# Half slots of an expert layer: the order of the W1 and W2 splits on ScalarE and VectorE

## The edit

Only half slots change. On ACT the rounding of the next slot's W1 and that of the slot's own W2 change places. On DVE the subtraction for W1 moves between the two pairs of sums, and that for W2 to the end of the slot. Full slots keep their order.

```diff
@@ ACT, slot(u)
-                w2h(version(u))
+                if half(u):
+                    w1h(version(u) + 1)
+                else:
+                    w2h(version(u))
                 act.wait_ge(s_bias, u - FIRST + 1)
                 silu(u, (0, 1), b1_now[:, par, :])
-                w1h(version(u) + 1)
+                if half(u):
+                    w2h(version(u))
+                else:
+                    w1h(version(u) + 1)
                 silu(u, (2, 3), b1_now[:, par, :])
@@ DVE, slot(u)
                 give(u - 2)
                 if half(u):
                     sums(u, (0, 1))
-                w2l(version(u))
-                if half(u):
+                    w1l(version(u) + 1)
                     sums(u, (2, 3))
-                h1h(u)
-                h1l(u, 0)
-                w1l(version(u) + 1)
-                xl(u + 1)
-                h1l(u, 1)
+                    h1h(u)
+                    h1l(u, 0)
+                    xl(u + 1)
+                    h1l(u, 1)
+                    w2l(version(u))
+                else:
+                    w2l(version(u))
+                    h1h(u)
+                    h1l(u, 0)
+                    w1l(version(u) + 1)
+                    xl(u + 1)
+                    h1l(u, 1)
```

## The program it belongs to

```python
def ffn(x, Wr1, br1, Wr2, br2, Ws1, bs1, Ws2, bs2, We1, be1, We2, be2):   # 2048 tokens of 256, I = 1024, E = 8, K = 2
    logits = relu(x @ Wr1 + br1) @ Wr2 + br2
    tg, ti = top_k(softmax(logits), K)
    tg = softmax(tg / K)
    out = silu(x @ Ws1 + bs1) @ Ws2 + bs2
    for e in range(E):
        h = silu(x @ We1[e] + be1[e]) @ We2[e] + be2[e]
        out = out + sum(tg * (ti == e), -1)[:, None] * h
    return out
```

## The kernel as it stood

| what | us |
|---|---|
| time, median of 3 runs | 461.12 (460.84 to 462.58) |
| the profiled execution's own time | 460.53 |
| its span | 458.7 |
| TensorE busy in the span | 435.8 (95%) |
| DVE busy | 369.8 (81%) |
| ACT busy | 310.1 (68%) |
| from 165 to 410 us, the slots: TensorE busy of 245 us | 241.2 |
| the same for DVE | 219.0 |
| the same for ACT | 193.8 |

### One profiled run, no edit

How to read it: one execution, slowest core, us unless ns; L and a number is a source line. 1 busy time by engine, 2 the same in 40 slices (tenths; PEclk the granted TensorE clock), 3 DMA queues, 4 the chain that set the end, 5 groups by cost and what they waited for, 6 DMA issues and landing times.

```text
span 458.7 us, 9107 instructions
## 1 busy us (share of the span) xinstructions
PE 435.8 (95%) x3445; PEld 393.4 (86%) x3445; DVE 369.8 (81%) x524; ACT 310.1 (68%) x577; POOL 189.9 (41%) x124
## 2 busy tenths in 40 slices
PE   8898979989999799999999999999999999999995
PEld 4775637447899799999999999999999999999995
DVE  4863974773689699799989979998997999885997
ACT  7763142554944668687977868797786879786475
POOL 3021899760000315583554556365485634231000
PEclk9999999989999899999999999999999999999999
DMA  8616601111000777577768858876785877203805
GB/s 285 223 51 193 250 4 46 46 46 47 1 1 2 293 275 251 193 269 275 271 219 249 302 181 266 286 268 220 239 299 189 271 280 249 104 35 106 274 2 183
DMA packets 28225, 83.08 MB, mean 181 GB/s; under 512 B 3525, under 2 KB 18446, under 8 KB 21398
## 3 DMA queue, kind: packets, MB, share of 16 engines
q1 hardware_dynamic: 24006, 71.49, 45.4%
q0 software_dynamic: 3744, 10.23, 6.0%
q10 hardware_dynamic: 432, 0.79, 0.5%
HBM read 72.78 MB, written 9.31 MB: 179 GB/s over the span
## 4 chain that ended last, share of the span: by engine, by line
PE 61%; DVE 8%; issue 2%; DMA 2%; ACT 1%; POOL 0%; DVEq 0%; POOLq 0%
PE psum L1197 29%; PE psum L1182 24%; PE psum L1175 4%; PE psum L1177 2%; PE psum L1211 2%; DMA xs<-rows_d,sources 2%; DVE odd L1429 1%; DVE h_lo L1309 1%; DVE scratch L1292 0%; DVE w L1269 0%; ACT h_hi L1085 0%; DVE odd L1426 0%; DVE odd L1423 0%; DVE x_split L1284 0%; POOL xs L1021 0%
## 5 line engine op out<-in xcount | busy, mean ns | idle before, releaser
L1021 POOL DMA_INDIRECT xs<-rows_d,sources x39 | 66.9, 1715 | 82.6 <-PE psum L1211 42.3
L1028 POOL DMA_INDIRECT ys_d<-y,places x39 | 65.9, 1691 | 83.7 <-DVE y L1325 77.0
L1197 PE MATMUL psum<-w,h_hi 128*128 128x256 f32 x464 | 83.7, 284 | 3.1 <-DVE h_lo L1309 3.1
L1182 PE MATMUL psum<-x_split,w 128*128 128x256 f32 x576 | 71.4, 283 | 3.6 <-issue 2.3
L1197 PEld LDWEIGHTS psum<-w,h_hi 128*128 128x128 f32 x464 | 71.4, 191 | 3.5 <-issue 3.5
L1309 DVE TENSOR_TENSOR h_lo<-scratch,h_hi 128x1024 fp32r<-128x1024 f32 (+1 forms) x64 | 68.3, 1072 | 7.5 <-ACT h_hi L1085 5.9
L1182 PEld LDWEIGHTS psum<-x_split,w 128*128 128x128 f32 x576 | 69.2, 188 | 5.2 <-issue 3.0
L1197 PE MATMUL psum<-w,h_lo 128*128 128x256 f32 x232 | 65.0, 280 | 0.0
L1197 PE MATMUL psum<-w_hi,h_hi 128*128 128x256 f32 x208 | 59.8, 287 | 0.0
L1197 PE MATMUL psum<-w_hi,h_lo 128*128 128x256 f32 x208 | 58.8, 283 | 0.0
L1197 PE MATMUL psum<-w_lo,h_hi 128*128 128x256 f32 x208 | 58.8, 283 | 0.0
(11 more groups left out here) (219 smaller groups left out, 914.8 us busy)
## 6 DMA issues: line engine op xcount, KB each, us to landing
raw<-in_W_dram SPq DMA_DIRECT2D x28, 1024.0 KB, 5.2
odd<-in_W_dram SPq DMA_DIRECT2D x24, 1024.0 KB, 5.2
image<-in_x_dram SPq DMA_DIRECT2D x6, 768.0 KB, 7.2
rows_d<-hrow SPq DMA_DIRECT2D x4, 512.0 KB, 2.9
raw<-ys_d SPq DMA_DIRECT2D x8, 256.0 KB, 4.7
odd<-ys_d SPq DMA_DIRECT2D x8, 256.0 KB, 6.5
image<-in_x_dram SPq DMA_DIRECT2D x4, 384.0 KB, 6.9
b_rows<-in_b_dram SPq DMA_DIRECT2D x1, 1152.0 KB
```

The source lines that it names most:

```text
L1021: pool.indirect_dma_start(xs[:, u % 2, j, :], None, rows_d, bass.IndirectOffsetOnAxis(ap=sources[:, tile:tile + 1].bitcast(U32), axis=0)). ...
L1028: pool.indirect_dma_start(ys_d, bass.IndirectOffsetOnAxis(ap=places[:, tile:tile + 1].bitcast(U32), axis=0), y[:, u % 2, j, :], None).then ...
L1182: mm = pe.matmul(to, w[wpar][:, c, i], x_split[:, par, part, c, :], start=(n == 0 and c == 0), stop=(n == 2 and c == 1))
L1197: mm = pe.matmul(RB[:, 0:M] if last and j else G2[par][:, j * M:(j + 1) * M], h[:, par, ic, j * P:(j + 1) * P], w[wpar][:, ic, :], start=( ...
```

## Timing with the edit

The edit saved 0.54% of the run time.

The changed kernel takes 458.88 us (median of 15 runs, 456.23 to 460.43) against 461.13 us for the kernel before (15 runs, 459.21 to 462.69). The ratio is 0.9946, 95% interval 0.9926 to 0.9966: about half a per cent faster.

A forecast was written before the change was run, and what follows sets the result against it. The prediction took TensorE to bound this stage: 461.1 us less 3.7 us of idle time, with about 0.5 us given back by handovers and full slots, made 457.9 us, range 456.8 to 460.8.

The forecast's parts named there:

- 0.1 us of handover: From DVE to TensorE behind a half slot: about 0.1 us of each gap (214.86 to 214.97), some of which may stay.
- When x's low part is ready: On DVE in the followed half slot: x's low part would end near 212.9 instead of 214.86, so all nine gaps should close.
- would hardly move: ACT's rounding of x, ending at 212.22, would hardly move because the silus ahead of it still wait for the same sums.
- the printed idle time, 3.7 us: TensorE's idle time in the slots: nine pieces before first products behind half slots, longest 0.7 us; all should close.
- about 0.5 us given back by handovers and by full slots: Loss set against the 3.7 us: handovers, and full slots whose DVE chain is nearly as long as TensorE's.
- in any case: On DVE after the half slot: the next unit's W2 split starts at 216.68 regardless of the half slot's later end.
- about 0.3 us later: DVE's half slot ends later: h1's second-half low parts wait for ACT's rounding; the W2 split then ends at about 215.7.
- its strongest way to a slower kernel: W1 load behind W2: ACT waits 1 us in each of nine half slots, DVE falls 5 us behind, 466 us; slower: 0.09.
- faster by over 0.5%: Whole kernel: the outcome given chance 0.68, against 0.23 for within 0.5% and 0.09 for slower.

## Looking back

### Why the prediction was right, and where its sum was off

The main cause of the outcome: DVE runs its work in program order. Before the change its split of the next unit's x (the subtraction that forms the low part), for which TensorE waits, stood behind a W2 split of 2.28 us that TensorE reads only after one more first product (x times W1). With that split moved to the end of half slots, the change shortened the nine half slots from 91.46 to 86.89 us, counted from one unit's first product to the next one's. With only that move made, and ACT's order and the place of DVE's W1 split behind the sums left as they were, the 24 slots took 239.13 us against 239.14 us with the full change, and the kernel had the ratio 0.9953 (95% interval 0.9933 to 0.9973) to the kernel before, against 0.9946 (0.9926 to 0.9966).

- **Which wait ends last.** The prediction named DVE's x split as what TensorE waits for behind each half slot, with 0.1 us of handover. Right: the nine waits are gone once it comes earlier.
- **When x's low part is ready.** It was to end about 2 us earlier, just behind ACT's rounding. Right for eight of the nine: from the first DVE instruction of a half slot to the end of x's low part it was 9.14 us before (236.32 to 245.46) and is 7.22 us in the same slot after (236.84 to 244.06), and counted from the slot's first product it came 1.8 to 1.9 us earlier in all eight. DVE now waits 0.2 us for ACT's rounding of x there. The ninth is the very slot that the prediction followed. ACT's W1 rounding waited 1.68 us for its load there, ACT's rounding of x ended 0.5 us later in the slot than before (7.82 us behind the first product, 7.30 us before) where it "would hardly move", and x's low part came only 1.4 us earlier. That was still enough to close the gap.
- **What closing the gaps is worth.** The prediction took the printed idle time, 3.7 us; the half slots gave 4.57 us. The printed idle time of a matmul is counted from the modelled end of the one before it, and matmuls overlap: in one gap the last matmul started at 214.36 and the next one at 214.97, 0.61 us apart where the pace is 0.12, so 0.49 us were lost and 0.33 us are printed. Counted so, the nine gaps come to 5.2 us, more than the half slots gave. The other 0.6 us lies in three half slots in which TensorE waits for nothing after the change but ran its matmuls more slowly: in two of them the second product (h1 times W2) took 5.62 us from its first matmul to its last, 5.43 us before, and the cause stays open. The Trainium skill says in "Perfetto Trace Analysis", section "Tensor Engine Instruction (MATMUL, LD_WEIGHTS)", that the end of a TensorE instruction in a trace is computed and not observed; by that the starts are the better measure, and the step sums of this case (4.57 us) lie between the two counts.
- **What is given back.** This term of the sum was mis-sized: "about 0.5 us given back by handovers and by full slots", and the eight full slots behind half ones gave back 2.25 us (73.96 against 71.71 us). All eight now end in a wait for DVE's x split, which is done about 0.1 us before TensorE goes on; before, two of them did. Their chain is ACT's W2 rounding, which cannot start until TensorE ends its second product, then DVE's W2 split, h1, W1 and x: 8.97 us before, 9.00 us after. Before, TensorE started its own work in that slot late, by the very gap that the change closes, and the slack of this chain was that lateness: in one such slot TensorE's first product began 0.13 us behind the start of ACT's W2 rounding before the change, and 0.26 us ahead of it after. The prediction had the W2 split of the next slot start at the same time "in any case", and so it did in the slot that it followed, within 0.1 us counted from the half slot's first product; it did not ask what that costs a TensorE that comes to this slot earlier. Closing one gap opened the next.
- **That it is this order and not a late DVE.** The prediction had DVE end a half slot about 0.3 us later, and it does: 0.28 us, counted from the slot's first product, in the half slot at 236 us, where no load was late. With the W2 subtraction left out of half slots, DVE had 2.28 us less to do ahead of each full slot behind one, and these eight still took 74.05 us. With W1 first in these slots as well, and the weight loads issued in the order in which buffers come free, they took 70.91 us, the 24 slots 236.66 us and the ratio fell to 0.9905 (0.9874 to 0.9937).
- **The loads.** The prediction expected them in time, and named as its strongest way to a slower kernel that a W1 load behind a W2 load would come late. It does so three times (3.4 us of ACT's time), one of them for 1.68 us, and opens no gap on TensorE behind a half slot, since x is ready over 1 us early in every one. The mechanism is real all the same: with W1 first in the full slots too and the old order of loads, ACT waited 25.2 us for weights and the 24 slots took 239.44 us instead of 236.66.

Net: 4.57 less 2.25 less 0.23 us in the other full slots is 2.09 us in the profiled slots, and 2.25 us between the medians, where 3.2 us were forecast. Two errors of opposite sign, 0.9 us too little for the gaps and about 2 us too little for what is given back, partly cancelled, and that the forecast came within 1 us of the time owes something to this luck. So does the forecast of "faster by over 0.5%": the measured 0.54% lies just over that line, and its interval, 0.34% to 0.74%, on both sides of it.

What is not settled: whether the exchange on ACT has a small effect of its own. With it and without it the 24 slots differ by 0.01 us, but their parts by 0.2 to 0.4 us in opposite directions, and the ratios by less than their intervals. Open, too, is why the same matmuls run at a slower pace in some slots, which makes up the 0.6 us above.

### What to carry to other kernels

When two engines feed a third in program order, sort each one's work by when the reader needs it: here the one split with the latest reader stood in front of the one with the earliest, and moving it was the whole gain that the runs resolve. Before counting the gaps in front of the bounding engine as won, measure the feeders' chain in the next stage from the event that starts it; where it is as long as that stage, part of the lateness just moves one stage on. And where work is put off, the loads that wait for its buffer are put off too, with every load queued behind them: reorder the queue with the work.

### What the runs showed of the hardware

A 1 MB weight load landed 5.1 us after its issue (median) in the slots before the change. With the W2 loads issued at the end of half slots, right in front of the next ones, it took 5.9 us into one buffer and 7.3 us into the other, though the mean rate over the slots stayed at 236 to 238 GB/s. The traffic came in bursts: in slices of 6.1 us the rate ran from 118 to 333 GB/s before and from 53 to 421 GB/s after, the thin end of the stretch left out. With the loads issued in the order in which buffers come free it was 5.4 and 5.3 us.

The handover from DVE to TensorE, from the recorded end of x's low part to the start of the first matmul that waits for it, was 0.09 to 0.11 us each time that TensorE waited.

TensorE's pace varied without any wait that the profile shows: the first product of a full slot, 48 matmuls of 128x256, took 5.44 to 5.78 us from its start to the start of what follows, in the profiles before and after, at a granted clock of 1.00 over the slots. The cause was not looked into.
